# Expert weights in four buffers, unchanged w3 left out, down weights rounded row by row

**Profile.** How to read it: one execution, slowest core, us unless ns; L and a number is a source line. 1 busy time by engine, 2 the same in 40 slices (tenths; PEclk the granted TensorE clock), 3 DMA queues, 4 the chain that set the end, 5 groups by cost and what they waited for, 6 DMA issues and landing times.

```text
span 325.3 us, 4354 instructions
## 1 busy us (share of the span) xinstructions
PE 296.2 (91%) x1480; PEld 246.3 (76%) x1480; DVE 208.5 (64%) x446; ACT 131.5 (40%) x211; POOL 80.9 (25%) x82
## 2 busy tenths in 40 slices
PE   0899999997999999889999879699799999999995
PEld 0899888885788788668887658588588888888883
DVE  4962488499999998799999933302836545523531
ACT  2485734946792004634413337345452122120200
POOL 5537000487100200000006331224715321022000
PEclk9999999998999999979999997899979999999999
DMA  7939930000720610000004997855645541323100
GB/s 231 373 129 322 404 130 2 1 0 2 275 75 0 218 43 1 0 2 0 0 2 130 325 326 256 308 165 184 200 152 180 193 129 70 126 65 129 66 32 32
DMA packets 22055, 42.95 MB, mean 132 GB/s; under 512 B 3185, under 2 KB 5281, under 8 KB 22034
## 3 DMA queue, kind: packets, MB, share of 16 engines
q1 hardware_dynamic: 18898, 34.25, 30.3%
q0 software_dynamic: 3136, 8.43, 8.6%
HBM read 30.07 MB, written 12.61 MB: 131 GB/s over the span
## 4 chain that ended last, share of the span: by engine, by line
PE 57%; DVE 26%; DMA 8%; issue 3%; ACT 3%; SPq 2%; DVEq 0%
PE bank L1124 14%; PE bank L1126 14%; PE bank L1125 14%; DMA w<-expert_w 7%; DVE work L869 6%; PE bank L1224 5%; PE bank L1233 3%; DVE top L909 3%; PE bank L1268 3%; DVE work L908 3%; DVE s L991 2%; DVE w_low L997 2%; DVE s L972 2%; DMA s<-x 1%; PE bank L1134 1%
## 5 line engine op out<-in xcount | busy, mean ns | idle before, releaser
L1124 PE MATMUL bank<-w_high,xnT_high 128*128 128x512 f32 (+2 forms) x192 | 73.4, 382 | 6.1 <-DVE s L991 2.6
L1126 PE MATMUL bank<-w_high,xnT_low 128*128 128x512 f32 (+2 forms) x192 | 72.8, 379 | 0.0
L1125 PE MATMUL bank<-w_low,xnT_high 128*128 128x512 f32 (+2 forms) x192 | 72.8, 379 | 0.0
L1124 PEld LDWEIGHTS bank<-w_high,xnT_high 128*128 128x128 f32 x192 | 36.9, 192 | 13.5 <-DVE s L991 2.9
L1224 PEld LDWEIGHTS bank<-xgT,w 128*128 128x128 f32 x256 | 33.7, 208 | 11.1 <-issue 8.9
L1125 PEld LDWEIGHTS bank<-w_low,xnT_high 128*128 128x128 f32 x192 | 37.0, 193 | 5.8
L1126 PEld LDWEIGHTS bank<-w_high,xnT_low 128*128 128x128 f32 x192 | 36.9, 192 | 5.7
L542 ACT ACTIVATE act_junk<-mag_rows,cur 128x1376 bf16<-128x1376 f32 x20 | 28.9, 1443 | 24.1 <-DVE cur L902 14.5
L1224 PE MATMUL bank<-xgT,w 128*128 128x128 f32 x256 | 34.3, 293 | 3.5 <-DMA w<-expert_w 3.1
L1124 PE MATMUL bank<-w_high,sdT_high 128*128 128x512 f32 (+1 forms) x88 | 35.3, 401 | 0.0
L1126 PE MATMUL bank<-w_high,sdT_low 128*128 128x512 f32 (+1 forms) x88 | 34.8, 396 | 0.0
(11 more groups left out here) (203 smaller groups left out, 477.9 us busy)
## 6 DMA issues: line engine op xcount, KB each, us to landing
slot_y<-y_sb SPq DMA_DIRECT2D x1, 4096.0 KB, 16.7
w<-expert_w SPq DMA_DIRECT2D x16, 256.0 KB, 3.6
slot_y<-y_sb SPq DMA_DIRECT2D x16, 256.0 KB, 2.3
w<-expert_w SPq DMA_DIRECT2D x6, 512.0 KB, 4.2
s<-w_gate_t SPq DMA_DIRECT2D x2, 1024.0 KB, 11.1
xn_rows<-mag_rows SPq DMA_DIRECT2D x1, 2048.0 KB, 8.6
w_raw<-w_up_t SPq DMA_DIRECT2D x2, 1024.0 KB, 6.9
w_raw<-w_down_t SPq DMA_DIRECT2D x2, 1024.0 KB, 6.3
```

The costliest lines, as they stand in the source:

```text
L1124: TE.matmul(dst, stat_high, mov_high, start=first, stop=False)
L1125: TE.matmul(dst, stat_high, mov_low, start=False, stop=False)
L1126: return TE.matmul(dst, stat_low, mov_high, start=False, stop=last)
```

**Starting point.**

| what | before |
|---|---|
| median of three runs | 326.11 us (324.75 to 329.06) |
| the profiled execution, its own time | 327.09 us |
| its span | 325.3 us, 4354 instructions |
| TensorE matmuls busy | 296.2 us, 91% |
| VectorE, ScalarE, GpSimd busy | 208.5, 131.5, 80.9 us |
| mean granted clock of TensorE | 0.973 |
| shares of the chain that ended last | PE 57%, DVE 26%, DMA 8% (all of it expert weights but about 1%) |

**Computes.**

```python
xn = layernorm(x)
# gated branch
s = silu(xn @ w_gate.T)
s = zero_the_half_of_smallest_magnitude(s)       # 688 of 1376 in each row
s = (s * (xn @ w_up.T)) @ w_down.T
# experts
scores = softmax(xn @ router_w + router_b) + router_bias   # router_bias is normal(0, 1)
idx, vals = top 2 of the experts in the 2 best of 4 groups
y = sum over e of gate[:, e] * ((silu(xn @ w1[e] + b1[e]) * (xn @ w2[e] + b2[e])) @ w3[e] + b3[e])
z = (silu(xn @ sw1 + sb1) * (xn @ sw2 + sb2)) @ sw3 + sb3
out = x + s * silu(y + z)
```

**Patch.** Four w12 buffers, conditional w3 loads, row-wise rounding.

w12 gets two more buffers, laid over xnT_low, which the up projection reads last; tile j's w12 goes to buffer j % 4, is loaded when tile j - 4 has been multiplied, and is left out when the expert is that of tile j - 4. w3 keeps two buffers and is left out when tile j has the expert of tile j - 2. No w12 is loaded for tiles that don't come. The first part of the down weights is issued ahead of the first two checks. ScalarE rounds the down weights in rows of 512 columns, one behind each silu from tile 6 on; VectorE does all eleven subtractions, nine between the tiles and two behind product_low(0); TensorE waits for them row by row. SyncE's loop over the pairs is unrolled.

```diff
-    LISTED = SLOT_TILES + 2
+    LISTED = SLOT_TILES + 4
...
+        w12_slots = [w12[:, 0, :], w12[:, 1, :], w12_more[:, 0, :], w12_more[:, 1, :]]
...
+            def load_w3(j, b, there=None):
+                e = expert_of(j)
+
+                def load():
+                    sp.dma_start(w3[:, b, :], expert_w3[bass.ds(e * P, P), :]).then_inc(w3_loaded[b], 16)
+
+                if there is None:
+                    load()
+                else:
+                    with sp.If(e == there):
+                        sp.sem_inc(w3_loaded[b], 16)
+                    with sp.If(e != there):
+                        load()
                 return e
...
-            def serve_pair(p):
+            def serve_pair(p, odd, coming=None):
 
                 for b in range(2):
                     j = p * 2 + b
+                    before_it = expert_of(j - 2)
                     sp.wait_ge(S["y_psum"], j - 1)
-                    there = load_w3(j, b)
-                    sp.wait_ge(S["h_psum"], j + 1)
-                    load_w12(j + 2, b, there)
+                    there = load_w3(j, b, before_it)
+                    if coming is None:
+                        sp.wait_ge(S["h_psum"], j + 1)
+                        load_w12(j + 4, odd * 2 + b, there)
+                    else:
+                        with sp.If(coming):
+                            sp.wait_ge(S["h_psum"], j + 1)
+                            load_w12(j + 4, odd * 2 + b, there)
                     sp.wait_ge(S["y_ready"], j - 1)
                     store_y(j - 2, b)
...
-            there = [load_w12(b, b) for b in range(2)]
+            for b in range(2):
+                load_w12(b, b)
             for b in range(2):
                 load_w3(b, b)
+            sp.wait_ge(S["up_psum"], NT * NP_)
+            for b in range(2):
+                load_w12(2 + b, 2 + b)
...
+            load_down_part(0)
             for b in range(2):
                 sp.wait_ge(S["h_psum"], b + 1)
-                load_w12(b + 2, b, there[b])
-
-            load_down_part(0)
-            serve_pair(1)
-            load_down_part(1)
-            serve_pair(2)
-            load_down_part(2)
-            load_down_part(3)
-            with sp.Fori(3, FULL_PAIRS) as p:
-                serve_pair(p)
+                load_w12(b + 4, b, expert_of(b))
+            for p in range(1, FULL_PAIRS):
+                serve_pair(p, p % 2, None if p + 2 < FULL_PAIRS else n_extra > p + 2 - FULL_PAIRS)
+                if p < 3:
+                    load_down_part(p)
+                if p == 2:
+                    load_down_part(3)
...
-            for k in range(BY_POOL):
-                low_down(k)
...
-                    if parts:
-                        rows, chunks = DOWN_PARTS[parts[b]]
-                        act.wait_ge(down_w_loaded[parts[b]], 16)
-                        nc.scalar.activation(down(w_high)[rows, chunks, :], down(w_raw)[rows, chunks, :], ACT.Copy
-                                             ).then_inc(S["wd_high_ready"], 1)
                     silu_h(p * 2 + b, b)
+                    if down_rows:
+                        high_down(down_rows[b])
...
+            for p in range(FULL_PAIRS):
+                pair(p, (p * 2 - 6, p * 2 - 5) if p >= 3 else ())
...
+            LOW_AFTER = {9: (0, 1), 10: (2, 3), 11: (4,), 12: (5,), 13: (6,), 14: (7,), 15: (8,)}
+            for j in range(5 + HALF, FULL):
+                mul_h(j, j % 2)
+                for k in LOW_AFTER[j]:
+                    low_down(k)
...
             product_low(0)
+            low_down(IC - 2)
+            low_down(IC - 1)
...
-                if t == 0:
-                    pe.wait_ge(S["wd_split"], IC)
-                elif t >= 2:
+                if t >= 2:
                     pe.wait_ge(S["o_ready"], t - 1)
                 for k in range(IC):
                     a, b = CHUNKS[k]
                     if k % 4 == 0:
                         pe.wait_ge(S["sdT_split"], 3 * t + k // 4 + 1)
+                    if t == 0:
+                        pe.wait_ge(S["wd_split"], k + 1)
```

More of the change, by code:

```diff
@@ L63, in gated_block_kernel @@
     BY_DVE = (2, 2)
-    BY_POOL = IC - HALF
     WINDOW = 7
@@ L116, in gated_block_kernel @@
             [("xnT_high", [P, HC, T], F32R)])
-        sdT_low, x_end, xnT_low = overlay([("sdT_low", [P, 2, IC * P], F32R), ("x_end", [P, 2, H], F32)],
+        w12_more, sdT_low, x_end, xnT_low = overlay([("w12_more", [P, 2, W12], F32)],
+                                          [("sdT_low", [P, 2, IC * P], F32R), ("x_end", [P, 2, H], F32)],
                                           [("xnT_low", [P, HC, T], F32R)])
@@ L239, in gated_block_kernel @@
             shared_psum ssil_ready shT_ready
-            w12_loaded0 w12_loaded1 w3_loaded0 w3_loaded1 xg_loaded0 xg_loaded1 xg_loaded2 xg_loaded3 xgT_psum xgT_ready
+            w12_loaded0 w12_loaded1 w12_loaded2 w12_loaded3 w3_loaded0 w3_loaded1 xg_loaded0 xg_loaded1 xg_loaded2 xg_loaded3 xgT_psum xgT_ready
             h_psum sil_ready hT_ready y_psum y_ready y_stored0 y_stored1 all_y_stored y_zero y_zeroed
@@ L247, in gated_block_kernel @@
         out_stored, yk_loaded = pair_of("out_stored"), pair_of("yk_loaded")
-        w12_loaded, w3_loaded = pair_of("w12_loaded"), pair_of("w3_loaded")
+        w12_loaded, w3_loaded = [S[f"w12_loaded{n}"] for n in range(4)], pair_of("w3_loaded")
         xg_loaded = [S[f"xg_loaded{n}"] for n in range(4)]
@@ L313, in expert_of, with load_w12 @@
                 return sp.value_load(tile_expert[0:1, bass.ds(j, 1)], min_val=0, max_val=E - 1)
-            def load_w12(j, b, there=None):
+            def load_w12(j, slot, there=None):
                 e = expert_of(j)
                 def load():
-                    sp.dma_start(w12[:, b, :], expert_w12[bass.ds(e * P, P), :]).then_inc(w12_loaded[b], 16)
+                    sp.dma_start(w12_slots[slot], expert_w12[bass.ds(e * P, P), :]).then_inc(w12_loaded[slot], 16)
                 if there is None:
@@ L325, in load_w12 @@
                     with sp.If(e == there):
-                        sp.sem_inc(w12_loaded[b], 16)
+                        sp.sem_inc(w12_loaded[slot], 16)
+                    with sp.If(e != there):
[9 more added lines that the diff above has]
+                        sp.sem_inc(w3_loaded[b], 16)
                     with sp.If(e != there):
@@ L364, in load_down_part @@
                              ).then_inc(down_w_loaded[n], 16)
+            load_down_part(0)
             for b in range(2):
                 sp.wait_ge(S["h_psum"], b + 1)
-                load_w12(b + 2, b, there[b])
-            load_down_part(0)
-            serve_pair(1)
-            load_down_part(1)
-            serve_pair(2)
-            load_down_part(2)
-            load_down_part(3)
-            with sp.Fori(3, FULL_PAIRS) as p:
-                serve_pair(p)
+                load_w12(b + 4, b, expert_of(b))
[5 more added lines that the diff above has]
+                    load_down_part(3)
             with sp.If(n_extra > 0):
-                with sp.Fori(0, PAIRS - FULL_PAIRS) as q:
-                    with sp.If(q < n_extra):
-                        serve_pair(q + FULL_PAIRS)
+                with sp.Fori(0, (PAIRS - FULL_PAIRS) // 2) as r:
+                    for odd in range(2):
+                        with sp.If(r * 2 + odd < n_extra):
+                            serve_pair(r * 2 + (odd + FULL_PAIRS), odd, r * 2 + (odd + 2) < n_extra)
             last = n_extra * 2 + FULL
@@ L466, in sum_bad @@
                 pool.partition_all_reduce(bad_all[:], bad[:], P, bass.bass_isa.ReduceOp.add).then_inc(bad_summed[h], 1)
[L468 to L473, removed]
             for j in range(FULL):
@@ L648, in copy_y, with high_down, pair @@
                 nc.scalar.activation(y_sb[:, b, :], bank[4 + b][:], ACT.Copy).then_inc(S["y_ready"], 1)
-            def pair(p, parts=()):
+            def high_down(k):
+                act.wait_ge(down_w_loaded[k // 4 if k < IC - 1 else 3], 16)
+                rows = slice(0, P if k < IC - 1 else I_LAST)
+                nc.scalar.activation(down(w_high)[rows, k, :], down(w_raw)[rows, k, :], ACT.Copy
+                                     ).then_inc(S["wd_high_ready"], 1)
+            def pair(p, down_rows=()):
                 first, second = (isinstance(p, int) and p == n for n in range(2))
@@ L687, in _ @@
             product_high(0)
+            high_down(IC - 1)
             for b in range(2):
@@ L1058, in _, with low_down @@
                 apply_mask(1, i)
[L1059 to L1064, removed]
+            def low_down(k):
                 rows = slice(0, P if k < IC - 1 else I_LAST)
-                dve.wait_ge(S["wd_high_ready"], len(DOWN_PARTS))
+                dve.wait_ge(S["wd_high_ready"], k + 1)
                 V.tensor_tensor(down(w_low)[rows, k, :], down(w_raw)[rows, k, :], down(w_high)[rows, k, :].bitcast(F32),
```

(10 more changed lines are left out.)

**Effect.** Slower: a run takes 1.3% more time than it did.

The changed kernel took 330.14 us (median of 4, 329.34 to 331.18) where the kernel before took 327.17 us beside it (median of 4). The ratio of the runs is 1.0131, with a 95% interval of 1.0086 to 1.0175. The profiled execution took 329.98 us, its span is 328.2 us with a mean granted clock of 0.972. Lengths of single executions are sure to 1 to 2 us only: the profiled execution of the kernel before took 327.09 us where the fastest took 323.81, and its expert stage took 59.9 us where that of the same kernel with one operation added at its end took 58.5.

A forecast was written before the change was run, and what follows sets the result against it. TensorE was taken as the limit in the expert stage's steady part; 11.7 us of waits and slow work removed, less 1 to 2 us of new waits, net some 10.5, took 326.1 to 315.5 us, range 311.5 to 320.5.

The forecast's parts named there:

- VectorE no longer shares the subtractions with GpSimd: Expert stage: listed among the changes that take away the cause of TensorE's three waits; no size of its own.
- The three waits for expert weights and their slow clock: Expert stage, TensorE: waits for w3, w12, w3 at 194.4, 209.4, 235.5, 6.9 us, plus slow work behind; 11.7 us gained.
- the give-back: Expert stage: 1 to 2 us of new waits, mostly for gathered rows or the third and fourth w12 at the start.
- the middle of the stage: Waits for w3 at 194.4 (2.26 us) and w12 at 209.4 (2.55), slow matmuls behind (1.6 and 1.5 more), all to go.
- The rival that the prediction named: Expert stage: SyncE falls behind, loads and stores come late, gaps and slow clock stay; 325 to 328 us; within 2% 0.13.
- The end of the stage: At 235.5 us: TensorE's 2.08 us wait for w3 and 1.7 us lost to the 0.66 clock behind it go.
- The tail behind it: The tail of eight output tiles behind the expert stage stays as it is.

**Why the prediction was wrong.**

The prediction was 315.5 us, 3.5% faster; the kernel became 1.3% slower, 330.14 against 327.17 us. The range, 311.5 to 320.5, missed it.

Two steps failed. The start of the program was put at nothing and cost 6.4 us; the new waits within the expert stage were put at some 1.2 us (11.7 of gains, 10.5 net) and took back 8.0. Of the 13.5 us between 10.5 less and 3.0 more these two make 13.2. The first alone made the kernel slower instead of slightly faster; without it the time, 323.6 us, would still have lain outside the range. (The forecast's own arithmetic is loose by little: 326.1 less 10.5 is 315.6, and 11.7 less 1 to 2 is 9.7 to 10.7.)

**The main cause of the slower time lies outside the expert stage and wasn't in the prediction at all: 6.4 us at the start of the program.** The change moved GpSimd's subtractions to VectorE and so changed which kind of operation GpSimd does last. The first iota of the program, at 1.99 us before, comes at 13.62 us, behind 11.93 us of waiting for nothing that the profile names; TensorE's first work waits for the constants behind it, until 16.02 in place of 9.62 us. With one small iota put in as GpSimd's last computation the changed kernel took 323.63 us, 6.5 us less, and the iota was at 1.99 us again. With one partition_all_reduce put at the very end of the kernel before, that kernel took 333.18 us beside 326.5, and its first iota came at 14.61 us. The prediction wrote only that "VectorE no longer shares the subtractions with GpSimd", as a gain; it should have asked what else those subtractions did. The trace before held the sign: 8.00 us of "issue" idle in front of them, behind a partition_all_reduce, where nobody waited for them. In front of the first iota stand 0.30 us where GpSimd's last computation of the execution is iota or tensor_tensor, and 11.9 and 12.9 where it is the reduce. What passes meanwhile the traces don't show; that GpSimd exchanges code is a guess from the operations it stands between. The Trainium skill ("Runtime: NRT & Kernel Launch", section "nrt_init cost") says that "A kernel on a runtime kept open starts from what the previous kernel left", and names SBUF, the engines' event flags and HBM; the traces here show such a carrying over for what GpSimd is ready to do, by these 0.30 against 11.9 and 12.9 us.

**The three waits for expert weights and their slow clock, counted at 11.7 us, did go, but the first two of them came back as others.** The step that failed here is the give-back, "1 to 2 us of new waits"; what was counted for the middle of the stage, 7.9 us, didn't come at all. Free of the start's delay (the run with the iota) the stage took 60.0 us from its first transpose to that of s, as before (59.9). Two things filled the room.

- At the start of the stage two w12 loads and a down part, 2 MB, go out together with the gathers of tiles 2 and 3. The prediction had named this as the likely place, with 1 to 2 us for all; TensorE waited 0.35 and 2.54 us, and the sixteen matmuls behind took 2.67 in place of 1.95 us. In the kernel with the experts read once and the store issued first, those loads were then issued two tiles later: the waits went, yet the kernel was no faster (ratio to before 0.979 where it was 0.978): waits of 1.37 and 2.50 us came further on, in 20 us in which the DMA engines were 98% busy at 355 GB/s. That these are then the limit is likely but not shown; fewer bytes together with a lighter SyncE weren't run.
- At tiles 6 to 10 the loads for the new expert, 2 MB of w12, meet the rest of the down weights, gathers and stores. SyncE took 4.3 to 5.0 us for a tile there, against TensorE's 3.1, and its stores of y landed late: ScalarE stood for one for 2.91 us until 209.9, and TensorE behind it for 2.77 us, with a granted clock of 0.66 from 208 to 218 us (sixteen matmuls in 3.78 us). The next stores held ScalarE too, one of them 5.42 us on its way. With 2.5 MB of down weights left out the wait of TensorE at this place was still 4.28 us, so bytes alone don't make it.

**The rival that the prediction named, SyncE falling behind with its table reads and branches, was real but not the whole.** It was given for 325 to 328 us, with the stage's gaps kept. With the experts read once into registers ahead of the stage, which leaves SyncE three table reads less for each tile, the kernel took 319.71 us in place of 323.63, so SyncE cost 3 to 4 us (3.2 by the stage). The prediction left it out of its sum, though the diff shows three table reads and four tests for each tile.

**The end of the stage was right.** It was to lose its wait for w3 (2.08 us) and the slow clock behind (1.7 us), 3.8 us together. From the first transpose of s to the first down product it went from 7.6 to 4.0 us, 3.6 less. The tail behind it took 86.5 us before and 86.1 after, as said.

So the sum, as it should have stood: 6.4 for the start, less 3.6 for the end of the stage, and nothing for its middle, where 7.9 us (11.7 less 3.8) had been counted: about +3 us, as measured. With the start's delay taken away the change gains 0.7% (323.6 us, ratio 0.993, 0.988 to 0.998).

**What to carry to other kernels.**

When a change moves an operation off an engine, look at what stood idle in front of it and at how the engine's program now ends; here the kind of computation with which GpSimd ended one execution set the start of the next, and a dummy iota in an idle place was worth 6.5 us. Loads issued sooner helped little here, where the DMA engines were 95% busy further on: add up the bytes from the stage's start to the point where they are needed, and compare with the rate the trace reaches, before crediting a wait as gone. And count the issuing engine's own time for each tile (reads, tests, branches) against the pace of the engine it serves, 4.3 to 5.0 against 3.1 us here; values that don't change can be read before the stage.

**What the runs showed of the hardware.**

- GpSimd stood idle for 7.1 to 8.6 us in front of the first iota or tensor_tensor behind a partition_all_reduce (8.00, 7.11, 7.98 and 8.61 us of "issue" in four kernels), and for 6.59 us in front of a reduce behind tensor_tensor; gathers in between passed without such a wait. At the start of an execution it was 11.9 and 12.9 us; the DMA engines are at nine tenths there, but why it is longer no run shows. It is paid where the program reaches the operation, and it is carried from one execution to the next.
- In the kernel after, SyncE's read of a table entry took 0.27 us in the median and up to 1.04, with 0.15 us of register work behind it, 44 times in the stage.
- After each gap of TensorE of 2.5 to 2.8 us in the kernel after, sixteen matmuls took 2.67 to 3.78 us in place of 1.95, with a granted clock of 0.83 over 185 to 195 us and 0.66 over 208 to 218 us. After a gap of 2.82 us in the kernel with the experts read once and the store issued first they kept 1.95 us and the clock stood at 1.00 from 209 to 215 us, so a gap of that length isn't always followed by a slow stretch.
